# A two-layer graph network's edge stage: edge data loaded for 2 and for 8 chunks at a time, and a loop body of 16 chunks

## Chip, core and metric

The kernel runs on one core of a Trainium2 chip. The time is that of one execution on the device, in microseconds (us); the number that counts is the median of three runs.

## What is computed

Two layers over a graph with 6250 nodes and 206250 edges, sorted by their target node. A node has 160 values, 64 scalars and 32 vectors of 3. Cut to what matters (layer 0; layer 1 differs in its scales, has relu for silu and no `alpha` and counts):

```python
h = silu(edge_scalars @ Wfc1);  w = h @ Wfc2                 # per edge: 192 weights
f0, f1 = x0 @ Wl1_0 * a, einsum('num,uv->nvm', x1, Wl1_1) * a  # per node: the table
e0, e1 = f0[edge_src], f1[edge_src]                          # gathered by edge
sh0, sh1 = edge_attr_sh[:, :1], edge_attr_sh[:, 1:4]         # the harmonics
mid0 = w0 * e0 * sh0
mid1 = w3 * einsum('eum,em->eu', e1, sh1)
mid2 = w1[:, :, None] * e0[:, :, None] * sh1[:, None, :]
mid3 = w2[:, :, None] * e1 * sh0[:, :, None]
n0..n3 = segment sums of mid0..mid3 over edge_dst            # means in layer 0
x = layernorm(x + sc + alpha * (concat(n0..n3) @ Wl2))       # layer 1 the same way
```

## The kernel before

The edges are cut into 403 chunks of 512, each of 4 tiles of 128 edges; the nodes into 49 tiles of 128. There are three stages: a head that makes `table0` (the node values times the first weights) from 13 quads of node tiles and stores it in DRAM; layer 0 over the 403 chunks, with the work of a node tile put in once every 8 chunks, which stores `table1` and `resid1`; layer 1 over the same chunks, which stores the output.

Each engine has its own queue and runs the steps in the order written; semaphores tie them together. For chunk c:

- SP (SyncE) starts the loads: `attr` (32 rows of 1 KB in layer 0, 10 rows of 2 KB in layer 1), `src` (the source index of each edge, 128 x 4 numbers, 16 bytes a row) and `sph` (the harmonics, 128 rows of 64 bytes). Each has a ring of 4 slots (RING), and each load waits until the data of chunk c-4 in its slot is used: `fc1_done` for `attr`, `rows_in` for `src`, `hot_ready` for `sph`. SP also loads and stores the node tiles.
- POOL (GpSimd) gathers, in four indirect DMAs of 128 rows, the table's rows named by `src` into `rows` (4 slots). It waits for `prod_done` (products of chunk c-4) and for `src_in`.
- PE (TensorE) computes fc1(c), fc2(c-1) and the window sums of c-2; ACT (ScalarE) the activation between them.
- DVE (VectorE) waits for the rows, spreads the harmonics (`sh_vec`, `hot`), multiplies (`prod`) and adds the sums of c-3 into `acc`.

The order is written by `over_steps`: the first 40 steps (HEAD) are written out, then a loop has a body of 8 steps (BODY) and 45 rounds, then the rest is written out. Step s holds chunk s and those parts of a node tile that are due: the table of numbers LOAD, STAGE, ... STORE says how many steps behind its base a tile's part comes (the base of tile n is 8 (n + 3), and 398 and 403 for the last two). POOL has nothing in a layer but the gathers; the first of layer 1 waits for all tiles of `table1`.

The lines to follow: L490 the gather, L370, L374 and L378 the loads of `attr`, `src` and `sph`, L387 to L404 node loads and stores, L343 and L350 a quad's load and store, L1115 fc1, L774 the first use of gathered rows, L817 the last product.

## Time and profile before

| | |
|---|---|
| median of three runs | 4138.98 us (4138.7 to 4143.3) |
| the profiled execution | 4145.17 us, its span 4143.4 us |
| PE, DVE, POOL busy | 87%, 82%, 75% |
| gathers on POOL | 3224, 950 ns on average |
| edge loads issued by SP | 2418 (806 each of `attr`, `src`, `sph`) |
| granted TensorE clock | 0.975 |

The profile is one execution; its rows give the engine, the line, the operation, what it writes and reads, the count, the busy time and mean, and how long the engine stood idle before it and what ended that. A high share of busy time does not tell who sets the pace: the waits do. SPq is SP's queue: its time is that of issuing a transfer, not of moving it.

### The profile page before, as it was taken

What the parts mean: (1) busy time and instruction counts of PE and PEld (TensorE: products, weight loads), DVE (VectorE), ACT (ScalarE), POOL (GpSimd) and SP (SyncE); (2) the same over time, 40 slices, a digit from 0 to 9 for tenths busy, and PEclk for the clock granted to TensorE, in tenths of its full rate; (3) what the DMA queues carried; (4) which work ended last, traced back from release to release, by engine and by line L of the source; (5) the groups of instructions that cost most, each with busy time, mean ns of one, the idle gap of its engine ahead of it and who ended that gap; (6) DMA issues with size and microseconds to landing.
All of it is one profiled execution on the core that took longest, in us unless ns stands there. A gap on an engine that the chain in (4) does not pass through costs nothing. (4 is left out here: it accounts for less than half of the span.)

```text
span 4143.4 us, 99030 instructions
## 1 busy us (share of the span) xinstructions
PE 3604.2 (87%) x24044; PEld 2894.9 (70%) x24044; DVE 3414.6 (82%) x12542; ACT 670.5 (16%) x1322; POOL 3095.1 (75%) x3248
## 2 busy tenths in 40 slices
PE   7888988898888889989878988888888888888887
PEld 6667766676667667767766767777777776777776
DVE  5788888888888888888867888888888888888887
ACT  1011211111121111112111111111111111111111
POOL 6777777777777777777757777777777777777776
PEclk8999999999999999999989999999999999999999
DMA  5333333333333333333323333333333333333332
GB/s 138 76 83 82 82 82 82 84 82 82 82 82 82 82 83 82 82 81 83 84 58 74 76 75 76 77 75 76 76 76 77 75 76 76 76 76 76 76 75 66
DMA packets 471117, 330.12 MB, mean 80 GB/s; under 512 B 300929, under 2 KB 412992, under 8 KB 471052
## 3 DMA queue, kind: packets, MB, share of 16 engines
q0 software_dynamic: 155280, 264.50, 27.2%
q1 hardware_dynamic: 314412, 63.63, 7.9%
q10 hardware_dynamic: 1360, 1.24, 0.1%
q8 instruction: 27, 0.44, 0.0%
q14 instruction: 38, 0.31, 0.0%
HBM read 312.94 MB, written 16.06 MB: 79 GB/s over the span
## 5 line engine op out<-in xcount | busy, mean ns | idle before, releaser
L490 POOL DMA_INDIRECT rows<-table,src x3224 | 3064.4, 950 | 1029.1 <-issue 872.0
L1150 PE MATMUL bank<-hot,prod 128*128 128x96 f32 x6448 | 1396.3, 298 | 443.5 <-DVE acc L837 434.4
L1150 PEld LDWEIGHTS bank<-hot,prod 128*128 128x128 f32 x6448 | 989.4, 193 | 697.5 <-DVE prod L817 465.2
L1152 PE MATMUL bank<-hot,prod 128*128 128x48 f32 x6448 | 1127.2, 257 | 0.0
L1152 PEld LDWEIGHTS bank<-hot,prod 128*128 128x128 f32 x6448 | 988.5, 194 | 0.0
L564 ACT ACTIVATE hidden<-bank 128x256 f32<-128x256 f32 (+1 forms) x806 | 395.1, 490 | 3138.5 <-PE bank L1115 3122.8
L774 DVE TENSOR_TENSOR sh_vec<-rows,sph 128x384 f32<-128x384 f32 x806 | 449.7, 558 | 448.9 <-DMA rows<-table,src 439.9
L809 DVE TENSOR_TENSOR prod<-bank,rows 128x256 f32<-128x256 f32 x1612 | 674.7, 419 | 105.3 <-PE bank L1132 2.6
L1115 PE MATMUL bank<-attr,fc1w 128*128 128x256 f32 (+1 forms) x1612 | 733.8, 538 | 2.9 <-ACT hidden L564 2.5
L1132 PEld LDWEIGHTS bank<-fc2w,hidden 100*128 100x128 f32 x3224 | 557.3, 193 | 207.2 <-issue 207.2
L1128 PE MATMUL bank<-fc2w,hidden 128*128 128x384 f32 x1612 | 614.3, 506 | 0.0
L1132 PE MATMUL bank<-fc2w,hidden 100*128 100x192 f32 x3224 | 599.9, 329 | 0.0
L813 DVE TENSOR_TENSOR prod<-bank,rows 128x192 f32<-128x192 f32 x1612 | 558.3, 346 | 0.0
L779 DVE TENSOR_REDUCE sh_dot<-sh_vec 128x128 f32<-128x384 f32 x806 | 471.9, 585 | 0.0
L768 DVE TENSOR_TENSOR hot<-hot,sph 128x384 f32<-128x384 f32 x806 | 444.1, 551 | 0.0
L1128 PEld LDWEIGHTS bank<-fc2w,hidden 128*128 128x128 f32 x1612 | 321.6, 200 | 139.7 <-issue 13.8
L817 DVE TENSOR_TENSOR prod<-bank,sh_dot 128x64 f32<-128x64 f32 x1612 | 343.2, 213 | 0.0
L1115 PEld LDWEIGHTS bank<-attr,fc1w 128*128 128x128 f32 (+1 forms) x1612 | 229.0, 182 | 27.4 <-ACT hidden L564 4.5
L789 DVE TENSOR_TENSOR hot<-iota,dst_rel 128x96 f32<-128x96 f32 x806 | 207.8, 258 | 29.9 <-PE bank L1156 4.1
L835 DVE TENSOR_TENSOR acc<-acc,bank 64x72 f32 x806 | 187.7, 233 | 11.2
L837 DVE TENSOR_TENSOR acc<-acc,bank 32x24 f32 x806 | 149.9, 186 | 11.2
L1156 PE MATMUL bank<-hot,ones 128*1 128x24 f32 x3224 | 147.1, 184 | 0.0
(109 smaller groups left out, 1540.0 us busy)
## 6 DMA issues: line engine op xcount, KB each, us to landing
rows<-table,src POOLq DMA_INDIRECT x3224
attr<-in_attr SPq DMA_DIRECT2D x403, 32.0 KB
src<-in_src SPq DMA_DIRECT2D x806, 2.0 KB
sph<-in_sph SPq DMA_DIRECT2D x806, 8.0 KB
attr<-in_attr SPq DMA_DIRECT2D x403, 20.0 KB
x_in_t<-in_xt SPq DMA_DIRECT2D x49, 96.0 KB, 2.7
x_in<-in_x SPq DMA_DIRECT2D x49, 80.0 KB, 2.3
table<-maps SPq DMA_DIRECT2D x49, 80.0 KB, 1.6
```

What stands on the lines that cost most here:

```text
L490: return nc.gpsimd.indirect_dma_start(out=rows[:, k, t, :], out_offset=None, in_=d[f"table{l}"][0:NT * P, :], in_offset=bass.IndirectOffse ...
L564: return nc.scalar.activation(hidden[0:n, h, 0:COLS[l]], hid_ps[0:n, 0:COLS[l]], h_func[l], scale=h_scale[l])
L768: return nc.vector.tensor_tensor(hot[:, h, :, 0:SPH, :], hot[:, h, :, SPH:SPH + 1, :].broadcast_to([P, TILES, SPH, WIN]), sph[:, slot, :, ...
L774: return nc.vector.tensor_tensor(sh_vec[:, h, :, :, :], rows[:, slot, :, MUL0:FEAT].rearrange("p t (m u) -> p t m u", m=VEC), sph[:, slot, ...
L779: return nc.vector.tensor_reduce(sh_dot[:, h, :, :], sh_vec[:, h, :, :, :].rearrange("p t m u -> p t u m"), AX.X, ALU.add)
L809: nc.vector.tensor_tensor(out[:, :, 0:C_AT].rearrange("p t (s u) -> p t s u", s=2), w[:, :, 0:2 * MUL0].rearrange("p t (s u) -> p t s u", ...
L813: nc.vector.tensor_tensor(out[:, :, C_AT:D_AT].rearrange("p t (m u) -> p t m u", m=VEC), w[:, :, C_AT:C_AT + MUL1].unsqueeze(2).broadcast_ ...
L1115: return mm(hid_ps[0:n, 0:COLS[l]], fc1w[l][:, :], attr[:, slot, 0:COLS[l]], start=True, stop=True)
L1128: return mm(ps[:, 0:2 * WNUM], hidden[:, h, q * P:(q + 1) * P], fc2w[0][:, :, :].rearrange("p b n -> p (b n)"), start=True, stop=True)
L1132: last = mm(ps[:, t * WNUM:(t + 1) * WNUM], hidden[0:H[1], h, e:e + P], fc2w[1][:, 0, :], start=True, stop=True)
L1150: mm(ps[:, 0:AB_COLS], p[:, 0:C_AT], o[:, 0:SPH, :].rearrange("p b w -> p (b w)"), start=(t == 0), stop=last, skip_group_check=True)
L1152: done = mm(ps[:, AB_COLS:COUNT_COLS], p[:, C_AT:PROD], o[:, 0:SPH + 1:SPH, :], start=False, stop=last, skip_group_check=True)
```

## The change

`src` and `sph` are loaded for 8 chunks in one transfer each (`load_group`), `attr` for 2 (`load_pair`), each into one of two buffers. A pair waits for fc1 of the chunk before it by three (`fc1_done`), a group for the products of the group before the last (`prod_done`, chunk c-9). The bytes stay, and so do the pieces: 16 bytes of `src` and 64 of `sph` for each partition and chunk. The first two groups and pairs of layer 0 are started in the head, those of layer 1 just ahead of the last tile's store. The loop's body has 16 steps, 48 are written out ahead of it, and 22 rounds follow. Stores of node tiles are one step later. The general path behind it (for edges outside their windows, not run here) takes the new buffers too.

```diff
 BODY = 8
-HEAD = 5 * BODY
+ROUND = 2 * BODY
+HEAD = 3 * ROUND
 BEHIND = 3
+PAIR = 2
...
-    head = min(HEAD, C // BODY * BODY)
-    n_bodies = (C - head) // BODY
+    head = min(HEAD, C // ROUND * ROUND)
+    n_rounds = (C - head) // ROUND
     base = [BODY * (n + BEHIND) for n in range(NT - 2)]
     base += [max(base[-1] + 6, C - 5), max(base[-1] + 11, C)]
-    assert head + BODY * n_bodies <= base[NT - 2] + 4
+    assert head + ROUND * n_rounds <= base[NT - 2] + 4
...
-    STORE = (17, 14)
+    STORE = (18, 15)
+    n_pairs, n_groups = -(-C // PAIR), -(-C // BODY)
+    assert n_pairs % 2 == 0
...
-        attr = sb("attr", [P, RING, CHUNK])
-        src = sb("src", [P, RING, TILES], i32)
-        sph = sb("sph", [P, RING, TILES, SPH])
+        attr = sb("attr", [P, 2, PAIR, CHUNK])
+        src = sb("src", [P, 2, BODY, TILES], i32)
+        sph = sb("sph", [P, 2, BODY, TILES, SPH])
...
+        def rows_landed(l, c, k):
+            each, slot = 16 * TILES // RING, ring(l, k)
+            return c * each + each * (l * C - slot + RING)
+        def pair_buf(l, k):
+            return (l * n_pairs + k // PAIR) % 2
+        def pair_loads(l, c, k):
+            return 4 * (c - k % PAIR) + (8 * l * n_pairs + 16 - 8 * pair_buf(l, k))
+        def group_buf(l, k):
+            return (l * n_groups + k // BODY) % 2
+        def group_loads(l, c, k):
+            return (c - k % BODY) + (8 * l * n_groups + 16 - 8 * group_buf(l, k))
...
             for s in range(head):
-                step(s, s % BODY, at_step(s))
-            if n_bodies:
-                with eng.Fori(0, n_bodies) as i:
-                    for k in range(BODY):
+                step(s, s % ROUND, at_step(s))
+            if n_rounds:
+                with eng.Fori(0, n_rounds) as i:
+                    for k in range(ROUND):
                         def tile(off, k=k):
                             if (k - off) % BODY:
                                 return None
-                            return i + ((head + k - off) // BODY - BEHIND)
-                        step(i * BODY + (head + k), k, tile)
-            for s in range(head + BODY * n_bodies, last + 1):
-                step(s, s % BODY, at_step(s))
+                            return i * (ROUND // BODY) + ((head + k - off) // BODY - BEHIND)
+                        step(i * ROUND + (head + k), k, tile)
+            for s in range(head + ROUND * n_rounds, last + 1):
+                step(s, s % ROUND, at_step(s))
...
-            def edge_loads(l, at, k):
-                one = bass.ds(at, 1)
-                return ((attr[0:(2 - l) * K1[l], k, 0:COLS[l]],
-                         d[f"attr{l}"][one, :, :].rearrange("o k e -> (o k) e")),
-                        (src[:, k, :], d["src"][one, :, :].rearrange("o p t -> (o p) t")),
-                        (sph[:, k, :, :].rearrange("p t m -> p (t m)"),
-                         d["sph"][one, :, :].rearrange("o p e -> (o p) e")))
-            def load_edges(l, c, k):
-                g, slot = chunk_no(l, c), ring(l, k)
-                at = held(sp, c)
+            def attr_load(l, at, n, b, i):
+                return (attr[0:(2 - l) * K1[l], b, i:i + n, 0:COLS[l]],
+                        d[f"attr{l}"][bass.ds(at, n), :, :].rearrange("c k e -> k c e"))
+            def src_load(at, n, b):
+                return src[:, b, 0:n, :], d["src"][bass.ds(at, n), :, :].rearrange("c p t -> p c t")
+            def sph_load(at, n, b):
+                return (sph[:, b, 0:n, :, :].rearrange("p c t m -> p c (t m)"),
+                        d["sph"][bass.ds(at, n), :, :].rearrange("c p e -> p c e"))
+            def load_pair(l, c, k):
+                n = min(PAIR, C - c) if isinstance(c, int) else PAIR
+                g, b = chunk_no(l, c), pair_buf(l, k)
                 if reached(g, RING):
-                    sp.wait_ge(fc1_done, g - 3)
+                    sp.wait_ge(fc1_done, g - 1 if l == 1 and isinstance(c, int) and c == 0 else g - 2)
                     sp.sem_inc(turn["sp"])
-                loads_of = edge_loads(l, at, slot)
-                sp.dma_start(*loads_of[0]).then_inc(attr_in[slot], 16)
-                if reached(g, RING):
-                    sp.wait_ge(rows_in[slot], slot_loads(g - RING, slot, 16 * TILES))
+                sp.dma_start(*attr_load(l, held(sp, c), n, b, 0)).then_inc(attr_in[b], 16)
+            def load_group(l, c, k):
+                n = min(BODY, C - c) if isinstance(c, int) else BODY
+                g, b = chunk_no(l, c), group_buf(l, k)
+                if reached(g, ROUND):
+                    early = l == 1 and isinstance(c, int) and c == 0
+                    sp.wait_ge(prod_done, 2 * (n_groups - 2) * BODY if early else 2 * (g - BODY))
                     sp.sem_inc(turn["sp"])
-                sp.dma_start(*loads_of[1]).then_inc(src_in[slot], 16)
-                if reached(g, RING):
-                    sp.wait_ge(hot_ready, g - 3)
-                    sp.sem_inc(turn["sp"])
-                sp.dma_start(*loads_of[2]).then_inc(sph_in[slot], 16)
+                sp.dma_start(*src_load(held(sp, c), n, b)).then_inc(src_in[b], 16)
+                sp.dma_start(*sph_load(held(sp, c), n, b)).then_inc(sph_in[b], 16)
...
-            first_early = max(0, n_quads - 9)
             for q in range(n_quads):
                 if q + QUAD_SLOTS < n_quads:
                     load_quad(q + QUAD_SLOTS)
                 store_quad(q)
-                if 0 <= q - first_early < RING:
-                    load_edges(0, q - first_early, q - first_early)
-            early = min(RING, n_quads - first_early)
+                if q == max(0, n_quads - 9):
+                    load_group(0, 0, 0)
+                if q == max(0, n_quads - 7):
+                    load_pair(0, 0, 0)
+                    load_pair(0, PAIR, PAIR)
+                if q == max(0, n_quads - 3):
+                    load_group(0, BODY, BODY)
             for l in range(2):
                 def step(c, k, tile):
-                    if in_range(c, C) and reached(c, early if l == 0 else RING):
-                        load_edges(l, c, k)
+                    if k % PAIR == 0 and in_range(c, C) and reached(c, 2 * PAIR):
+                        load_pair(l, c, k)
+                    if k % BODY == 0 and in_range(c, C) and reached(c, 2 * BODY):
+                        load_group(l, c, k)
                     if tile(LOAD) is not None:
                         if l == 1 and isinstance(c, int) and tile(LOAD) == 0:
                             sp.wait_ge(res_stored[0], 16 * (NT - 1))
                             sp.wait_ge(res_stored[1], 16)
                         load_node(l, tile(LOAD))
                     if l == 0 and isinstance(c, int) and tile(STORE[0] - 1) == NT - 1:
-                        for e in range(RING):
-                            load_edges(1, e, e)
+                        for e in range(0, 2 * PAIR, PAIR):
+                            load_pair(1, e, e)
+                        for e in range(0, 2 * BODY, BODY):
+                            load_group(1, e, e)
...
             def gather(l, c, k):
-                g, slot = chunk_no(l, c), ring(l, k)
+                g, slot, b = chunk_no(l, c), ring(l, k), group_buf(l, k)
                 if reached(g, RING):
                     pool.wait_ge(prod_done, 2 * (g - 3))
-                pool.wait_ge(src_in[slot], slot_loads(g, slot))
+                pool.wait_ge(src_in[b], group_loads(l, c, k))
                 pool.sem_inc(turn["pool"])
                 for t in range(TILES):
-                    gather_tile(l, slot, t).then_inc(rows_in[slot], 16)
+                    gather_tile(l, slot, b, k % BODY, t).then_inc(rows_in[slot], 16)
...
             def spreads(l, c, k):
-                g, h, slot = chunk_no(l, c), half(l, k), ring(l, k)
-                dve.wait_ge(rows_in[slot], slot_loads(g, slot, 16 * TILES))
-                dve.wait_ge(sph_in[slot], slot_loads(g, slot))
-                sh_times(h, slot).then_inc(vec_made, 1)
+                g, h, slot, b, i = chunk_no(l, c), half(l, k), ring(l, k), group_buf(l, k), k % BODY
+                dve.wait_ge(rows_in[slot], rows_landed(l, c, k))
+                dve.wait_ge(sph_in[b], group_loads(l, c, k))
+                sh_times(h, slot, b, i).then_inc(vec_made, 1)
                 dve.wait_ge(hot_made, g + 1)
-                spread_hot(h, slot).then_inc(hot_ready, 1)
+                spread_hot(h, b, i).then_inc(hot_ready, 1)
...
             def fc1(l, c, k):
-                g, slot = chunk_no(l, c), ring(l, k)
+                g, b = chunk_no(l, c), pair_buf(l, k)
                 if reached(g, 1):
                     pe.wait_ge(hidden_ready, g)
-                pe.wait_ge(attr_in[slot], slot_loads(g, slot))
-                fc1_mm(l, slot).then_inc(fc1_done, 1)
+                pe.wait_ge(attr_in[b], pair_loads(l, c, k))
+                fc1_mm(l, b, k % PAIR).then_inc(fc1_done, 1)
```

What now stands where. On SP, the start of the loop of layer 0 before (`ISA` is a wait, a register's or a semaphore's instruction):

```order
L370 ISA [waits fc1_done]
L370 DMA attr<-in_attr0 32x256
L372 ISA
L374 ISA [waits rows_in0]
L374 DMA src<-in_src 128x4
L378 ISA [waits hot_ready]
L378 DMA sph<-in_sph 128x16
L367 REGISTER_ALU
L370 ISA [waits fc1_done]
L370 DMA attr<-in_attr0 32x256
```

and after:

```order
L391 ISA [waits fc1_done]
L391 DMA attr<-in_attr0 32x2x256
L399 ISA
L401 ISA [waits prod_done]
L401 DMA src<-in_src 128x8x4
L402 ISA
L402 DMA sph<-in_sph 128x8x16
L391 ISA [waits fc1_done]
L391 DMA attr<-in_attr0 32x2x256
```

The three loads of a chunk became one pair and, in each eighth chunk, two group loads right behind it; seven chunks of eight have no `src` or `sph` load.

On SP, between the stores of the last two tiles of layer 0, before:

```order
L404 DMA resid1<-res_out 128x160 [waits res_ready]
L370 DMA attr<-in_attr1 10x512 [waits fc1_done]
L374 DMA src<-in_src 128x4 [waits rows_in3]
L378 DMA sph<-in_sph 128x16 [waits hot_ready]
L370 DMA attr<-in_attr1 10x512 [waits fc1_done]
...
L378 DMA sph<-in_sph 128x16 [waits hot_ready]
L401 DMA table1<-maps 128x160 [waits maps_ready]
```

and after:

```order
L428 DMA resid1<-res_out 128x160 [waits res_ready]
L391 DMA attr<-in_attr1 10x2x512 [waits fc1_done] x2
L401 DMA src<-in_src 128x8x4 [waits prod_done]
L402 DMA sph<-in_sph 128x8x16
L401 DMA src<-in_src 128x8x4 [waits prod_done]
L402 DMA sph<-in_sph 128x8x16
L425 DMA table1<-maps 128x160 [waits maps_ready]
```

Twelve loads of four chunks became six loads of sixteen chunks (four, for the attributes). In the head, on SP, the loads for layer 0 stood one chunk behind each of the stores of quads 4 to 7; they now stand behind those of quads 4 (group), 6 (two pairs) and 10 (group), which at its end reads:

```order
L362 DMA hidden<-in_xt 96x2x512 [waits table_mm]
L369 DMA table0<-rows 128x4x160 [waits pair_act,pair_dve]
L362 DMA prod<-in_xt 96x2x128 [waits table_mm]
L369 DMA table0<-rows 128x4x160 [waits pair_act,pair_dve] x2
L401 DMA src<-in_src 128x8x4
L402 DMA sph<-in_sph 128x8x16
```

## Rows read from the trace of the kernel before

**Rows 1.** The page, busy time and share of the span by engine.

```profile
PE 3604.2 (87%) x24044; PEld 2894.9 (70%) x24044; DVE 3414.6 (82%) x12542; ACT 670.5 (16%) x1322; POOL 3095.1 (75%) x3248
```

**Rows 2.** Waits: engine, line, waited for: us in total, times, longest us.

```profile
POOL rows L490 <- issue: 872.0, 2862, 0.3
DVE sh_vec L774 <- DMA rows<-table,src: 439.9, 632, 9.9
POOL rows L490 <- DVE prod L817: 109.1, 358, 0.3
```

**Rows 3.** Timeline, POOL, first and last gathers: start, us, engine, line, operation.

```profile
51.19 1.04 POOL L490 DMA_INDIRECT rows<-table,src  x1 [19.82 <-DMA table<-rows]
...
2077.11 0.95 POOL L490 DMA_INDIRECT rows<-table,src  x1 [0.30 <-issue]
2105.64 0.94 POOL L490 DMA_INDIRECT rows<-table,src  x1 [27.59 <-DMA table<-maps]
...
4123.91 0.95 POOL L490 DMA_INDIRECT rows<-table,src  x1 [0.30 <-issue]
```

**Rows 4.** Windows in both layers, line L490 alone: us, busy us (count), clock, DMA.

```profile
60.00:2070.00 2010.00, 1522.99 (x1599) 0.97 0.37 82
2110.00:4120.00 2010.00, 1521.21 (x1605) 0.99 0.33 76
```

**Rows 5.** Timelines of POOL and of SP, around 2009 us.

```profile
2008.91 0.95 POOL L490 DMA_INDIRECT rows<-table,src  x1 [0.30 <-issue]
2010.17 0.94 POOL L490 DMA_INDIRECT rows<-table,src  x1 [0.31 <-issue]
...
2009.21 0.33 SPq L374 DMA_DIRECT2D src<-in_src  x1
```

**Rows 6.** The same around 2020 us.

```profile
2020.17 1.32 POOL L490 DMA_INDIRECT rows<-table,src  x1 [0.30 <-issue]
...
2019.85 0.36 SPq L374 DMA_DIRECT2D src<-in_src  x1
```

**Rows 7.** Timelines of four engines: fc1 of 381, products of 380, gather of 384.

```profile
1964.82 0.70 PE L1115 MATMUL bank<-attr,fc1w 128*128 128x256 f32 x2
...
1965.84 0.34 SPq L370 DMA_DIRECT2D attr<-in_attr  x1
...
1965.98 0.94 POOL L490 DMA_INDIRECT rows<-table,src  x1 [0.30 <-issue]
...
1971.66 0.21 DVE L817 TENSOR_TENSOR prod<-bank,sh_dot 128x64 f32<-128x64 f32 x1
...
1982.43 0.95 POOL L490 DMA_INDIRECT rows<-table,src  x1 [0.30 <-DVE prod L817]
```

**Rows 8.** Timelines of SP and PE at the end of the head.

```profile
38.14 0.38 SPq L350 DMA_DIRECT2D table<-rows  x1
38.56 0.50 SPq L370 DMA_DIRECT2D attr<-in_attr  x1
...
40.14 0.57 SPq L343 DMA_DIRECT2D hidden<-in_xt  x1
...
44.30 0.49 PE L1106 MATMUL bank<-nodew,hidden 96*128 96x128 f32 x2 [1.05 <-DMA hidden<-in_xt]
```

**Rows 9.** Timelines of ACT and SP between the layers: last maps, loads, store.

```profile
2101.49 0.53 ACT L613 ACTIVATE maps<-bank,node_a 128x320 f32<-128x320 f32 x1 [1.64 <-PE bank L1193]
...
2102.20 0.35 SPq L378 DMA_DIRECT2D sph<-in_sph  x1
2103.01 0.34 SPq L401 DMA_DIRECT2D table<-maps  x1
```

**Rows 10.** The page: DMA queues (packets, MB, share), slowest landing of a load.

```profile
q1 hardware_dynamic: 314412, 63.63, 7.9%
...
q8 instruction: 27, 0.44, 0.0%
q14 instruction: 38, 0.31, 0.0%
...
prod<-in_xt SPq DMA_DIRECT2D x8, 384.0 KB, 5.8
```

More of the change, by code:

```diff
@@ L163, in build @@
         table0_stored = [sem(f"table0_stored{k}") for k in range(RING)]
-        attr_in = [sem(f"attr_in{k}") for k in range(RING)]
-        src_in = [sem(f"src_in{k}") for k in range(RING)]
-        sph_in = [sem(f"sph_in{k}") for k in range(RING)]
+        attr_in = [sem(f"attr_in{k}") for k in range(2)]
+        src_in = [sem(f"src_in{k}") for k in range(2)]
+        sph_in = [sem(f"sph_in{k}") for k in range(2)]
         rows_in = [sem(f"rows_in{k}") for k in range(RING)]
@@ L450, in general @@
                         sp.sem_inc(turn["sp"])
-                        for dst, source in edge_loads(l, at, 0):
+                        for dst, source in (attr_load(l, at, 1, 0, 0), src_load(at, 1, 0), sph_load(at, 1, 0)):
                             sp.dma_start(dst, source).then_inc(gen_loaded, 16)
```

30 lines of the change are left out of this document (14 added, 16 removed).

## The prediction

> **What bounds the kernel now.** I read the busy shares first, then the waits, then POOL's own order of time, and SP's beside it.
>
> The busy shares point at TensorE (87%) and VectorE (82%), with POOL at 75% [rows 1]. That is misleading, and the waits show it. POOL's idle time before its gathers is put down to "issue" 2862 times and to VectorE 358 times, and neither is ever longer than 0.3 us [rows 2]. A gather is followed by the next one after the same 0.30 us whether or not a semaphore stood between them. VectorE, on the other hand, waits 439.9 us for rows that POOL's gathers bring [rows 2], and TensorE waits for VectorE. So POOL sets the pace: 3224 gathers, one after the other, of 0.946 us and 0.305 us between them, 1.251 us each.
>
> The four ends of the two layers close the sum [rows 3]. The first gather starts at 51.19. Layer 0 has 1612 gathers, from 51.19 to 2078.06. Then 27.6 us without a gather, until the last stored tile of `table1` has landed. Layer 1 runs from 2105.64 to 4124.86, and 18.5 us of tail follow: 51.2 + 2026.9 + 27.6 + 2019.2 + 18.5 = 4143.4, the whole span. The time can change only in the head, in the pause between the layers, in the tail, or through the step of 1.251 us.
>
> The step is not quite constant. (2077.11 - 51.19) / 1611 is 1.2576 us in layer 0, (4123.91 - 2105.64) / 1611 is 1.2528 us in layer 1 [rows 3]. Against 1.251 that is 10.6 and 2.9 us, 13.5 us in all; the windows say the same, 952 ns a gather in layer 0 and 948 ns in layer 1 [rows 4]. Where does it come from? A `src` load issued at 2009.21, 0.30 us after a gather started, leaves the next one at 0.94 us [rows 5]. One issued at 2019.85, 0.32 us before a gather starts, goes with a gather of 1.32 us [rows 6]. This is a pattern, not a pair: I counted 95 gathers that had a `src` load in that phase, 10.5 us too long together, 0.11 us on average, 0.145 where the load was well inside and 0.38 at most; in the other phase some 600 loads cost nothing. `sph`, attribute and node loads issued in the harmful phase cost nothing measurable. So it goes with the `src` load, whose pieces are the smallest (16 bytes a row).
>
> **What the change does, part by part.**
>
> *Fewer issues on SP.* Of 2418 edge loads 608 are left. SP is on no path inside the layers, since POOL never waits for `src` (above). Worth 0 by itself; what hides it is POOL's step.
>
> *Does the new gating make POOL wait?* A group's `src` for chunk c is now issued when SP has passed the wait for fc1 of chunk c-3, and products of chunk c-9. For chunk 384, fc1 of 381 ends at 1965.52, SP issues right behind it (the attribute load at 1965.84 waits for that same matmul), and POOL's first gather of 384 starts at 1982.43 [rows 7]: 16.6 us. Two earlier issues and the slowest landing of the page, 5.8 us [rows 10], fit in with 10 us to spare. So 0. TensorE needs a pair of attributes three chunks, 15 us, after it is asked for; 0 too. The stores moved from step 17 to 18 (14 to 15 in layer 1) are needed by nobody for a further chunk; queued behind them are attribute pairs with that same margin.
>
> *Loops of 16 chunks.* On POOL the gap is 0.30 us at a loop's edge as elsewhere, so half the edges give nothing. On VectorE the loop body of layer 0 grows from 277 to 560 instructions, registers and waits counted. A delay there first eats the 10.6 us by which products of chunk 380 (end at 1971.87) are ahead of the gather of 384 that needs them [rows 7], then the idle 18% of VectorE [rows 1], 0.9 us a chunk. Cost 0; the rival below says when not.
>
> *The `src` loads beside the gathers.* Two groups a layer are loaded while no gather runs, 49 a layer run beside them: 98 in place of some 800. The 10.5 us go. What comes? SP's loads in that place would be the attribute pair at about 1965.84 and `src` some 0.6 us behind, at about 1966.45, 0.5 us after the gather of 1965.98 [rows 7]. That is close to the harmless phase [rows 5], but the group has eight times the pieces. By the mean of SP's queue (7.9% of 16 engines for 314412 packets [rows 10], 17 ns a packet) the 2048 pieces of `src` and `sph` keep an engine busy for 2.1 us, and `src` alone for about half of it, so it reaches the end of one gather, rarely two. The bounds: 0 (it ends in time, or it is the number of loads that counts and they stay in phase) and 0.38 us (the row of 1.32). I take 0.145 us once a group, since a long burst covers a gather's end whole: 98 x 0.145 = 14.2. The term is +14.2 - 10.5 = +3.7 us, from -13.5 to +26.7.
>
> *Head.* TensorE waits 1.05 us at 44.30 for a quad's data whose load was issued at 40.14; SP issued three edge loads from 38.56 in front of it [rows 8]. The changed SP has none at that place, so the load can go 1.6 us sooner, and the wait of 1.05 goes; then TensorE itself is next. The second group is issued two stores later, where SP waited anyway. -1.0 us, from -1.1 to +1.
>
> *The pause between the layers.* ScalarE has the last maps at 2102.02, but SP is still issuing twelve edge loads and stores them at 2103.01 [rows 9]. Six are left. A 512-row store was issued in 0.38 us, the 32-row attribute load behind it in 0.50 [rows 8], so an issue hardly grows with its rows, and SP is free in time: -0.9 us. If it did grow with the rows, four loads of 8 x 0.35 us would end at 2109.3: +6.3.
>
> *Tail.* Nothing in it changes: 0.
>
> Sum: +3.7 - 1.0 - 0.9 = +1.8 us. The span would be 4145.2. The profiled execution took 4145.17, 1.8 more than its span, and the median of the runs is 6.2 us below it, 4138.98. With the same distance the forecast is 4138.98 + 1.8 = **4140.8 us**.
>
> **The rivals.**
>
> *The big `src` loads miss the gathers' ends.* For it: in the place of [rows 7] the phase is near the harmless one, and the phase is the same in each round, since all engines follow POOL. Against it: the burst is eight times as long. -10.5 - 1.9 = -12.4: 4126.6 us; 4123.6 if all of the 13.5 us goes.
>
> *The big loads cost more than the small ones (the slower side).* The place is the last third of a gather, once each eight chunks, the price between two gathers of 0.145 us and one of 0.38 a group: 28.4 or 37.2 us instead of 14.2, so 4155.0 or 4163.8. It decides (slower by over 0.2%) from 0.21 us a group on. For it: the cost seems to go with 16-byte pieces under way at a gather's end, and there are more at once. Against it: I see no load but `src` that does it, so the mechanism is not known, and it may be the issue that counts.
>
> *VectorE has to fetch its loop anew in each round.* In the trace all code came in 27 + 38 packets [rows 10], too few for 90 rounds of any engine: bodies of 277 instructions stay. Whether 560 stay, no row shows. One wait of up to 5.8 us a round hides under the 10.6. Only if each of five pieces of the body were waited for, at say 3.5 us (an estimate between the page's quick and slow landings), 17.5 us a round would exceed the 14.4 us of idle time in 16 chunks, by 3.1 us x 44 rounds: 4277 us. The Trainium skill, "Advanced Engine Details and Errata", section "ISA Cache", gives 32 KB for this (128 KB on TensorE), in two lines of 16 KB or 256 instructions; by that rule 560 instructions don't fit, and fetches would come back in each round. The trace agrees with 16 KB for one queue (0.44 MB in 27) and has 8 KB for the other (0.31 MB in 38).
>
> **How the numbers follow.** 0.2% is 8.3 us, about what a measurement of this kernel can tell from no change. Forecast (same) 0.44; miss (faster) 0.28; dear loads (slower) 0.24; code (slower) 0.04. That makes faster 0.28, same 0.44, slower 0.28. The range runs from near the miss to near the dear end, 4125 to 4162; outside it I leave the code rival and the ends of both others.
>
> **What would show it.** In the changed profile: POOL's waits for `src` stay under a microsecond, else the gating step is wrong. First gather at about 50.2; pause of about 26.7. The busy time of the gathers in 60:2070 and 2110:4120: by the forecast 2 us more than before over both, by the miss about 10 less, by the dear loads 15 to 25 more. The long gathers should stand once each eight chunks, behind the `src` load. Instruction packets far above 65 would show code being fetched in the loops; if VectorE's delay then reached POOL, POOL's wait for products would pass 0.3 us. The forecast is wrong if the extra time per group is under 0.04 or over 0.21 us.

## The result, and the profile of the changed kernel

The changed kernel takes 4170.88 us (median of 4 runs, 4166.34 to 4171.08) against 4139.82 for the kernel before beside it (4138.70 to 4143.30). The ratio is 1.0071, 95% interval 1.0056 to 1.0086. It is slower by 31 us, where 4140.8 was forecast, and outside the range.

The profiled execution took 4166.34, the quickest of the four, with a span of 4164.5. Every line answering to the trace of before is 30 higher in the code (the gather is L520, sh_vec L804, the spread of hot L798, the first sum into acc L859). The page first: the queues (packets, MB, share), which answer to [rows 10], and the group of the gathers (busy, mean ns; idle).

```profile
q1 hardware_dynamic: 286658, 63.51, 7.6%
q14 instruction: 297, 2.43, 0.2%
q8 instruction: 35, 0.57, 0.1%
```

Waits (us in total, times, longest), which answer to [rows 2]:

```profile
DVE sh_vec L804 <- DMA rows<-table,src: 309.0, 418, 9.7
DVE acc L859 <- issue: 125.6, 47, 3.2
POOL rows L520 <- DVE prod L847: 91.1, 299, 0.3
```

POOL's first and last gathers, as [rows 3], and the two windows of line L520, as [rows 4]:

```profile
49.86 1.04 POOL L520 DMA_INDIRECT rows<-table,src  x1 [18.34 <-DMA table<-rows]
...
2083.53 0.95 POOL L520 DMA_INDIRECT rows<-table,src  x1 [0.30 <-issue]
2111.11 1.38 POOL L520 DMA_INDIRECT rows<-table,src  x1 [26.64 <-DMA table<-maps]
...
4145.07 0.95 POOL L520 DMA_INDIRECT rows<-table,src  x1 [0.30 <-issue]
```

```profile
60.00:2070.00 2010.00, 1525.03 (x1593) 0.93 0.34 82
2110.00:4120.00 2010.00, 1524.21 (x1592) 0.95 0.31 75
```

The same sum as in the prediction closes again. The head is 1.3 us shorter (49.86 for 51.19) and the pause 0.95 (26.64 for 27.59). The starts of layer 0 span 2033.67 us instead of 2025.92, those of layer 1 2033.96 instead of 2018.27: +7.75 and +15.69. The tail is 18.5 as before. Together +21.2; the spans differ by 21.1 (4164.5 and 4143.4). So the whole loss of the profiled execution is in the step from gather to gather, and it is not in waits of POOL: none is over 0.3 us. The gathers themselves are longer. Counted over the trace, 137 of the 3224 gathers were over 20 ns longer than 0.946 us before, 15.6 us together; now it is 247, with 39.5 us: 23.9 us more, as much as the steps grew. The other three executions took about 5 us more than the profiled one; where, no trace shows.

Two things are new: q14 has 297 packets for 38, and VectorE waits for "issue" once a round, 2.7 to 3.2 us, where it waited 0.2 us at most. Both are seen at one edge of the loop. VectorE first (start, us, line, operation, idle before):

```profile
1104.76 0.22 DVE L847 TENSOR_TENSOR prod<-bank,sh_dot 128x64 f32<-128x64 f32 x1
1108.00 0.17 DVE L859 TENSOR_TENSOR acc<-acc,bank 64x24 f32 x1 [3.02 <-issue]
...
1109.78 0.56 DVE L804 TENSOR_TENSOR sh_vec<-rows,sph 128x384 f32<-128x384 f32 x1
1110.25 0.55 DVE L798 TENSOR_TENSOR hot<-hot,sph 128x384 f32<-128x384 f32 x1
1110.72 0.59 DVE L809 TENSOR_REDUCE sh_dot<-sh_vec 128x128 f32<-128x384 f32 x1
```

and POOL beside it:

```profile
1107.92 0.94 POOL L520 DMA_INDIRECT rows<-table,src  x1 [0.30 <-issue]
1109.16 0.94 POOL L520 DMA_INDIRECT rows<-table,src  x1 [0.30 <-issue]
1110.41 1.21 POOL L520 DMA_INDIRECT rows<-table,src  x1 [0.30 <-issue]
1111.93 0.95 POOL L520 DMA_INDIRECT rows<-table,src  x1 [0.30 <-issue]
```

VectorE stands still for 3.02 us, takes up its work without waiting for anything, and 2.4 us later one gather takes 1.21 us. This repeats: in each of the 15 rounds from 785 to 1916 us the gather at this place was long, by 0.10 to 0.37 us, and with it three to five others of the 64 in the round, together 0.75 us a round; in the same stretch of the kernel before it is 0.39 us in 64 gathers. In 400 to 2000 us the trace has 119 packets of 8 KB on q14, six a round, and before it had none.

What the long gather has in common with all others that are long: it *starts* (1110.41) while VectorE works on the spread of hot (1110.25 to 1110.80). That is the second half of what had to be tested.

### The profile page after: what moved, and what is told of

Same layout as the page of the kernel before. It is cut to its first block and busy times, and to the rows that moved or that the text cites. A ratio compares the mean times of both kernels' runs of the same rounds, so it can differ in the third digit from the quotient of the medians.

```text
span 4164.5 us, 90957 instructions
## 1 busy us (share of the span) xinstructions
PE 3688.8 (89%) x24044; PEld 3011.9 (72%) x24044; DVE 3410.2 (82%) x12542; ACT 670.9 (16%) x1322; POOL 3118.9 (75%) x3248
## 3 DMA queue, kind: packets, MB, share of 16 engines
q14 instruction: 297, 2.43, 0.2%
## 5 line engine op out<-in xcount | busy, mean ns | idle before, releaser
L520 POOL DMA_INDIRECT rows<-table,src x3224 | 3088.0, 958 | 1026.5 <-issue 889.5
L1180 PE MATMUL bank<-hot,prod 128*128 128x96 f32 x6448 | 1417.4, 303 | 399.5 <-DVE acc L867 393.2
L1180 PEld LDWEIGHTS bank<-hot,prod 128*128 128x128 f32 x6448 | 1040.3, 200 | 594.1 <-DVE prod L847 257.3
L1182 PE MATMUL bank<-hot,prod 128*128 128x48 f32 x6448 | 1159.7, 263 | 0.0
L1182 PEld LDWEIGHTS bank<-hot,prod 128*128 128x128 f32 x6448 | 1027.7, 201 | 0.0
L1145 PE MATMUL bank<-attr,fc1w 128*128 128x256 f32 (+1 forms) x1612 | 768.2, 560 | 2.9 <-ACT hidden L594 2.5
L1162 PEld LDWEIGHTS bank<-fc2w,hidden 100*128 100x128 f32 x3224 | 574.1, 198 | 220.7 <-issue 200.7
L804 DVE TENSOR_TENSOR sh_vec<-rows,sph 128x384 f32<-128x384 f32 x806 | 450.7, 559 | 314.2 <-DMA rows<-table,src 309.0
L1158 PE MATMUL bank<-fc2w,hidden 128*128 128x384 f32 x1612 | 639.4, 523 | 0.0
L1162 PE MATMUL bank<-fc2w,hidden 100*128 100x192 f32 x3224 | 614.7, 335 | 0.0
L798 DVE TENSOR_TENSOR hot<-hot,sph 128x384 f32<-128x384 f32 x806 | 444.5, 552 | 0.0
L1158 PEld LDWEIGHTS bank<-fc2w,hidden 128*128 128x128 f32 x1612 | 335.0, 208 | 151.1 <-issue 29.6
L859 DVE TENSOR_TENSOR acc<-acc,bank 64x24 f32 x806 | 130.5, 162 | 131.5 <-issue 125.6
```

The lines of the kernel that those rows point to most:

```text
L520: return nc.gpsimd.indirect_dma_start(out=rows[:, slot, t, :], out_offset=None, in_=d[f"table{l}"][0:NT * P, :], in_offset=bass.IndirectOf ...
L798: return nc.vector.tensor_tensor(hot[:, h, :, 0:SPH, :], hot[:, h, :, SPH:SPH + 1, :].broadcast_to([P, TILES, SPH, WIN]), sph[:, b, i, :, ...
L804: return nc.vector.tensor_tensor(sh_vec[:, h, :, :, :], rows[:, slot, :, MUL0:FEAT].rearrange("p t (m u) -> p t m u", m=VEC), sph[:, b, i, ...
L1145: return mm(hid_ps[0:n, 0:COLS[l]], fc1w[l][:, :], attr[:, b, i, 0:COLS[l]], start=True, stop=True)
L1158: return mm(ps[:, 0:2 * WNUM], hidden[:, h, q * P:(q + 1) * P], fc2w[0][:, :, :].rearrange("p b n -> p (b n)"), start=True, stop=True)
L1162: last = mm(ps[:, t * WNUM:(t + 1) * WNUM], hidden[0:H[1], h, e:e + P], fc2w[1][:, 0, :], start=True, stop=True)
```

## The experiments

Theory: VectorE's code of 16 chunks is fetched anew in each round, VectorE loses 3 us, and while it catches up its operations lie elsewhere against POOL's gathers, some of which are then held. It has three steps: that it is VectorE's loop; that its delay is what matters, not the fetch; and that certain operations hold a gather. Rivals: the grouped transfers themselves (the prediction's dear loads), the fetch's own traffic, any further work on VectorE, and TensorE's granted clock, which fell from 0.975 to 0.937 with the change. Ratios are to the kernel before, run beside each on the same chip; its median was 4141.74 beside the first four, then 4149.49 (the next four), 4143.29 (three) and 4154.74 (the last four).

### Which part of the change costs

Four kernels take the change apart. Three are the kernel before, with a body size of its own for each engine and single loads as before:

```diff
+HEADS = {8: 40, 16: 48}
+BODY_OF = {'sp': 16, 'pool': 16, 'act': 16, 'dve': 16, 'pe': 16}
...
-        def over_steps(eng, step, last):
+        def over_steps(eng, name, step, last):
...
+            body = BODY_OF[name]
```

All engines at 16:

> The kernel before (single loads, 3 for each chunk) with the loop bodies of 16 chunks alone, on all engines. Theory F (code): VectorE's body of 16 chunks is fetched anew in each round, VectorE falls behind the rows, and its operations with two SBUF inputs then meet the starts of gathers and lengthen them: 4160 to 4173 us, some 300 instruction packets instead of 65, gathers 950 to about 957 ns on average. Theory L (loads): the group loads lengthen the gathers: within 4 us of the kernel before, 4136 to 4144, whatever the code does.

Only VectorE (`'dve': 16`, the others 8):

> The kernel before with the body of 16 chunks on VectorE alone, the other four engines keep 8. Theory F: the same 4160 to 4173 us and some 300 packets, since only VectorE's code is too long. Rival: it is TensorE's loop (its granted clock fell from 0.975 to 0.937) or SP's; then 4136 to 4144.

All but VectorE:

> The kernel before with bodies of 16 chunks on SP, POOL, ScalarE and TensorE, and 8 on VectorE. Theory F: 4136 to 4144 us, about 65 packets. Rival (TensorE's or SP's loop): 4160 to 4173.

The fourth is the changed kernel with groups of 4 chunks and bodies of 8, so grouped loads without the long loop:

```diff
-ROUND = 2 * BODY
-HEAD = 3 * ROUND
+ROUND = BODY
+HEAD = 5 * ROUND
+GROUP = 4
```

> The changed kernel with sources and harmonics for 4 chunks at a time instead of 8, so that a body of 8 chunks is enough; attributes for 2 as in the change. Theory F: the loss is gone, and the head's and the pause's 1.0 and 0.9 us show: 4134 to 4141 us. Theory L: 200 groups run beside gathers instead of 98, so the loss stays or grows: 4155 to 4190.

| kernel | us, median | ratio, 95% interval |
|---|---|---|
| all at 16 | 4177.58 | 1.0084, 1.0067 to 1.0101 |
| VectorE alone at 16 | 4172.89 | 1.0074, 1.0057 to 1.0091 |
| all but VectorE at 16 | 4143.52 | 1.0004, 0.9994 to 1.0013 |
| grouped loads, body of 8 | 4140.81 | 0.9995, 0.9985 to 1.0004 |

VectorE's body alone brings all of the loss (all at 16 came out 5 us above the theory's range, the other three inside theirs), and loads in groups of 4 bring none. The page and the waits go with it. VectorE alone at 16:

```profile
q14 instruction: 298, 2.44, 0.2%
...
DVE acc L833 <- issue: 131.6, 47, 3.3
DVE sh_vec L778 <- DMA rows<-table,src: 315.9, 474, 9.9
```

All but VectorE at 16, with as many waits at the same place, and none long:

```profile
q14 instruction: 43, 0.35, 0.0%
...
DVE sh_vec L778 <- DMA rows<-table,src: 433.6, 626, 9.9
DVE acc L833 <- issue: 9.5, 47, 0.2
```

The other engines' bodies of 16 chunks stay: the other queue of code, q8, has 35 packets for 27, and of the 35 only one falls between 400 and 2000 us.

### Is it the fetch or the delay?

The kernel before, bodies of 8, with a stall made of two sums at the head of each round:

```diff
+            def pad():
+                for i in range(2):
+                    nc.vector.tensor_reduce(pad_out[:, i : i + 1], dst_rel[:, 0:1536], AX.X, ALU.add)
...
                 def step(c, k, tile):
+                    if k == 0 and in_range(c, C):
+                        pad()
```

> The kernel before with its loops of 8 chunks, and at the head of each round VectorE does two sums over 128x1536 (one SBUF input, about 1.8 us each, results used by nobody), so that it falls 3.4 us behind, as long as the code fetch stalls it in the changed kernel (3.2 us), but twice as often, and with no code fetched (q14 stays at about 40 packets). Theory D (the stall costs by its delay: VectorE catches up, out of step with the gathers, and its two-input products hold some of them): +30 to +70 us, 4170 to 4210, the mean gather at 956 to 970 ns. Rival T (it is the fetch's own transfers, on the DMA engines that serve the gathers, that cost): 4136 to 4150, mean gather 950 to 952.

4226.66 us, ratio 1.0186 (1.0169 to 1.0203): +77 us, more than the theory's range, on its side. No code is fetched, the stall is 3.40 us, and the gathers have grown by 24 ns each (page, timeline, page):

```profile
q14 instruction: 38, 0.31, 0.0%
```

```profile
1122.53 3.40 DVE L786 TENSOR_REDUCE pad_out<-dst_rel 128x1 f32<-128x1536 f32 x2
```

```profile
L491 POOL DMA_INDIRECT rows<-table,src x3224 | 3141.7, 974 | 1033.5 <-issue 902.9
```

A stall without a fetch does it, so the fetch's traffic isn't needed. The mean gather of 974 ns is over the theory's 956 to 970 too. Twice as many stalls cost 2.5 times what the changed kernel loses: with one each eight chunks VectorE has hardly caught up when the next one comes (it waits for rows at 203 chunks of 806).

### Does VectorE's place against the gathers matter?

The kernel before with a small sum in each chunk, ahead of sh_vec (128x256, then 128x128), or behind the last product (128x128):

```diff
+            def pad():
+                nc.vector.tensor_reduce(pad_out[:, :], pad_in[:, :], AX.X, ALU.add)
...
                 dve.wait_ge(sph_in[slot], slot_loads(g, slot))
+                pad()
                 sh_times(h, slot).then_inc(vec_made, 1)
```

> The kernel before, with one extra VectorE sum per chunk (one SBUF input, 128x256, about 0.33 us by the rows of like reductions) between the wait for rows and the product sh_vec; its result is used by nobody. Theory L (a gather that starts while a VectorE operation with two SBUF inputs is under way is held until that operation ends): before, sh_vec and the spread of hot start 0.05 to 0.2 us into a gather and end about 1.03 us later, just ahead of the next start at 1.25 us. Moved by 0.33 us they end 0.15 to 0.3 us behind it, one gather of each chunk is held that long: +120 to +210 us, 4260 to 4350, and the mean L490 gather grows from 950 to about 995 ns. Rival P (GpSimd sets the pace, VectorE's extra 0.33 us lies in its idle time of 0.55 us a chunk ahead of sh_vec): 4136 to 4150, the gather stays at 950 ns, and the idle time ahead of the first operation on the rows shrinks by 0.3 us a chunk.

> The kernel before, with the extra VectorE sum ahead of sh_vec at half the width (128x128, about 0.2 us), the result used by nobody. Theory L: the two products then end 0 to 0.2 us behind the next gather's start: +30 to +120 us, 4170 to 4260, between the kernel before and the one with 128x256. Rival P (VectorE's time is covered): 4136 to 4148.

> The kernel before, with the same extra VectorE sum (128x128, about 0.2 us a chunk), but behind the last product of the chunk instead of ahead of sh_vec. VectorE does the same work as in the run with the sum ahead. Theory L: sh_vec still starts on the arrival of the rows, in the harmless place, for most chunks; VectorE has 0.2 us less to catch up with after its node work, so some more chunks drift: 4140 to 4165, and clearly below the run with the sum ahead. Rival B (any more work on VectorE costs, wherever it is): as long as the run with the sum ahead, within 0.3%.

| sum | us, median | ratio, 95% interval |
|---|---|---|
| ahead, 128x256 | 4228.35 | 1.0189, 1.0168 to 1.0209 |
| ahead, 128x128 | 4194.18 | 1.0108, 1.0091 to 1.0125 |
| behind, 128x128 | 4164.13 | 1.0035, 1.0023 to 1.0046 |

The order is the theory's, and the same work costs three times as much ahead of the products as behind them. The size ahead was overrated (79 us for 120 to 210, a mean gather of 975 ns for 995); the other two are inside their ranges. The profiled execution of the last took 4150.51, 14 us under its median; where the others lost more, no trace shows. The waits of the first show why VectorE's work is covered and yet costs: it still waits for rows 437 times,

```profile
DVE pad_out L787 <- DMA rows<-table,src: 255.2, 437, 9.8
POOL rows L492 <- DVE prod L824: 196.9, 646, 0.3
```

POOL never waits for products over 0.3 us, and in 675 of the 806 chunks a gather starts inside the spread of hot; 603 of these gathers were held. Here 1153.19 lies between 1153.06 and 1153.61:

```profile
1152.26 0.42 DVE L787 TENSOR_REDUCE pad_out<-pad_in 128x1 f32<-128x256 f32 x1
1152.60 0.55 DVE L777 TENSOR_TENSOR sh_vec<-rows,sph 128x384 f32<-128x384 f32 x1
1153.06 0.55 DVE L771 TENSOR_TENSOR hot<-hot,sph 128x384 f32<-128x384 f32 x1
...
1151.93 0.95 POOL L492 DMA_INDIRECT rows<-table,src  x1 [0.30 <-issue]
1153.19 1.25 POOL L492 DMA_INDIRECT rows<-table,src  x1 [0.30 <-issue]
```

Such pairs, taken from all of a trace, give a law. For gathers that start during the spread of hot, in the kernel with the 128x128 sum behind the products (ns, means; the rows with two gathers or more):

| the spread began before the gather | spread ends after the gather's start | gather longer by | gathers |
|---|---|---|---|
| 50 to 100 | 476 | 349 | 4 |
| 100 to 150 | 433 | 306 | 15 |
| 150 to 200 | 376 | 249 | 2 |
| 200 to 250 | 319 | 191 | 13 |
| 250 to 300 | 280 | 153 | 12 |
| 300 to 350 | 217 | 89 | 26 |
| 350 to 400 | 178 | 51 | 30 |
| 400 to 450 | 125 | 4 | 24 |
| 450 to 500 | 74 | -2 | 34 |

The gather is longer by the time to the operation's end less 127 ns, or by nothing. Over the 99 gathers with more than 160 ns to go, the difference is 127.2 ns with a standard deviation of 2.0. Over eight kernels that have the two products as they were (the kernel before, the changed one, six experiments), 1626 of 1668 such gathers are within 15 ns of the law. In the other 42 the spread began under 28 ns before the gather; these gathers weren't held, and the spread took 0.59 to 0.62 us there, for 0.55. That is no sharp edge: ten more gathers had the spread begun 23 to 27 ns before them and were held in full, by 0.39 to 0.41 us. Each gather starts 1.25 us after the last; sh_vec and the spread together take 1.03 us. In the kernel before, sh_vec mostly starts on the arrival of rows, 0 to 0.3 us into a gather (642 of 756 chunks inside the loops), and both end in time. In the changed kernel that is 459 of 756, since it waits for rows only 418 times (632 in [rows 2]).

### Does the kind of operation matter?

Both operations made one-input multiplications in the changed kernel, with a 128x256 sum ahead of them so that VectorE's work stays about the same, code fetches included (319 packets on q14; below, the spread's part of the edit):

```diff
-                return nc.vector.tensor_tensor(
+                return nc.vector.tensor_scalar(
                     hot[:, h, :, 0:SPH, :],
                     hot[:, h, :, SPH:SPH + 1, :].broadcast_to([P, TILES, SPH, WIN]),
-                    sph[:, b, i, :, :].unsqueeze(3).broadcast_to([P, TILES, SPH, WIN]), ALU.mult)
+                    0.5, None, ALU.mult)
```

> The changed kernel (loops of 16, grouped loads), with VectorE's two products of two SBUF inputs, sh_vec and the spread of hot, replaced by multiplications by a constant (one SBUF input each, same outputs in shape and place, so the harmonics are left out of the result), and a sum of one input over 128x256 ahead of them, so that VectorE has about the same work. The code fetch and its stall stay (q14 about 297 packets, 47 stalls of about 3 us). Theory L (the stall costs only because two-input operations then hold gathers): the mean gather is back at 947 to 949 ns and the time at 4120 to 4138, below even the kernel before. Rival R (it is the recovery of VectorE's lost time, whatever it runs, or the fetch itself): 4155 to 4172, mean gather 955 or more.

4154.96 us, ratio 1.0027 (1.0016 to 1.0037): far above the theory's range and at the lower edge of the rival's, which begins at 4155. The mean gather, 953 ns for 958, lies between the two. So "two-input" was wrong in the theory. The number of inputs is thus not what decides: gathers that start in a one-input multiplication were held by the same law, only that it ends sooner. All 115 with more than 160 ns to go and an operation begun over 50 ns before them are within 15 ns of it (233 ns to the end, 104 ns longer, on average). What lengthened no gather were sums (TENSOR_REDUCE) and operations with an input from the banks. (In this kernel alone some 30 gathers that started in such an operation, or in none, were 21 to 60 ns longer; in each a one-input multiplication began about 0.5 us into the gather.) In the kernel with stalls 257 gathers began inside the long sums, with 975 ns to go on average, and were 1 ns longer. So both operations were made into sums over as many elements (sh_vec's part of the edit):

```diff
-                return nc.vector.tensor_tensor(
-                    sh_vec[:, h, :, :, :], rows[:, slot, :, MUL0:FEAT].rearrange("p t (m u) -> p t m u", m=VEC),
-                    sph[:, b, i, :, 1:SPH].unsqueeze(3).broadcast_to([P, TILES, VEC, MUL1]), ALU.mult)
+                return nc.vector.tensor_reduce(
+                    red_out[:, 4:8], rows[:, slot, :, MUL0:FEAT], AX.X, ALU.add)
```

In the changed kernel, and in the kernel before:

> The changed kernel with sh_vec and the spread of hot each replaced by a sum of one SBUF input over the same 128x384 elements into 4 columns (the harmonics and sh_vec's content are left out of the result, hot and sh_vec hold constants). VectorE's code fetches and stalls stay (q14 about 297), its work grows by 0.05 us a chunk. Theory L (the class of operation holds gathers; sums were under way at hundreds of starts and never lengthened one): mean gather 947 to 949 ns, 4122 to 4138. Rival R (VectorE's late start itself costs): 4155 to 4172.

> The kernel before with the same replacement (both operations as sums, harmonics left out of the result), no code fetch. Theory L: mean gather 947 to 949 ns, 4124 to 4136, and within 5 us of the changed kernel with the same replacement: the whole difference between the two kernels hangs on the operations that hold gathers. Rival R: the two still differ by 20 us or more.

4139.22 us (0.9962, 0.9948 to 0.9976) and 4138.74 (0.9963, 0.9948 to 0.9977). Both are 1 to 3 us over their ranges, which took the kernel before at about 4139 us, where it took 4154.74 here; the equality of the two is the result. With the fetches still there, the changed kernel with the sums is as fast as the one before with them:

```profile
q14 instruction: 297, 2.43, 0.2%
...
L522 POOL DMA_INDIRECT rows<-table,src x3224 | 3057.8, 948 | 1028.0 <-issue 901.2
...
DVE acc L860 <- issue: 124.8, 45, 3.2
```

The kernel before with the same sums:

```profile
L492 POOL DMA_INDIRECT rows<-table,src x3224 | 3049.6, 946 | 1029.5 <-issue 886.7
```

Both kernels are 0.4% quicker than the kernel before, the share that held gathers take there. Over 20 ns longer than 0.946 us are 24 gathers (2.1 us together) and 14 (0.6 us), for 247 and 39.5 us in the changed kernel. (The profiled executions, 4137.67 and 4130.88, differ by more than the medians: in the first even an undisturbed gather took 949 ns, in the second 946. The other four executions of the second took 4138 to 4140.) This is the decisive pair: the stalls of 3 us are harmless by themselves, and so is the fetch. So is the clock: it was granted at 0.943 in the first and 0.978 in the second, and they take the same time.

### Can the order avoid it?

With the two products complete, only their place moved. The spread ahead of the wait for rows:

```diff
-                dve.wait_ge(rows_in[slot], slot_loads(g, slot, 16 * TILES))
                 dve.wait_ge(sph_in[slot], slot_loads(g, slot))
-                sh_times(h, slot).then_inc(vec_made, 1)
                 dve.wait_ge(hot_made, g + 1)
                 spread_hot(h, slot).then_inc(hot_ready, 1)
+                dve.wait_ge(rows_in[slot], slot_loads(g, slot, 16 * TILES))
+                sh_times(h, slot).then_inc(vec_made, 1)
```

> The kernel before, complete in its work, with the spread of hot ahead of the wait for rows and sh_vec alone behind it (the sources' and harmonics' loads stay single; the load of harmonics waits for sh_vec instead of the spread). Theory L: sh_vec starts on the rows' arrival and ends 0.5 us earlier in the gather than the pair did, so drift of up to 0.5 us no longer reaches the next start, and the spread falls at 0.2 to 0.4 us of another gather: the 11 us of lengthened gathers mostly go, 4128 to 4140, mean gather 947 to 949 ns. Rival W (the sum that follows sh_vec now waits for its completion, about 0.1 us a chunk, VectorE falls behind more often): 4140 to 4155.

> The changed kernel, complete in its work, with the same order on VectorE (spread of hot, wait for rows, sh_vec, sum). The stalls of code fetching stay (q14 about 297). Theory L: most of the 20 to 30 us goes, since both operations have 0.5 us more room: 4130 to 4150; some gathers stay held while VectorE catches up after each stall. Rival W (order matters little, VectorE's delay itself costs): 4160 to 4175.

4189.94 (1.0114, 1.0097 to 1.0131) and 4199.37 (1.0135, 1.0118 to 1.0152): both expectations fell, each by 50 us, and the rivals' ranges by 35 and 24 us. The law held, my place for the spread did not. It no longer follows the rows but VectorE's own work, and starts anywhere in a gather; in the first kernel 211 gathers were held in it, for 43 us. Then the spread behind the last product:

```diff
                         products(l, c, k, 1)
+                        dve.wait_ge(hot_made, chunk_no(l, c) + 1)
+                        spread_hot(half(l, k), ring(l, k)).then_inc(hot_ready, 1)
```

> The kernel before, complete in its work, with the spread of hot behind the chunk's last product instead of behind sh_vec. By the phases in the trace of before, sh_vec then runs alone at 0.1 to 0.7 us of a gather and the spread starts near 0.4 us of another, so both have 0.4 to 0.7 us to drift before they meet a start: theory L 4128 to 4140, mean gather 947 to 949 ns. Against it: the sum now waits for sh_vec's completion and TensorE gets hot 0.5 us later; as in the run with the spread first, VectorE's place may follow its own work instead of the rows: 4145 to 4190.

> The changed kernel, complete in its work, with the spread of hot behind the chunk's last product. Theory L with the place as in the run above: the stalls (q14 about 297) cost less, 4132 to 4155. Against it, as above: 4165 to 4200. In both cases the lengthened gathers are those that begin inside one of the two operations, held until 0.127 us before its end.

In the kernel before 4149.14 us, ratio 0.9988 (0.9979 to 0.9998), by 5.6 us quicker and just outside its interval, alone among twelve complete versions. The place was as worked out: the spread starts 0.3 to 0.5 us into a gather in 491 of 755 chunks, and 46 gathers begin inside it for 103 before. The gain was not: the theory's range (4128 to 4140, mean gather 947 to 949 ns) fell. The mean gather is 950 ns as before, and fewer gathers, 73 for 137, were held for longer each, 14.6 us together for 15.6. So the law accounts for 1 of the 5.6 us; where the rest comes from is not shown. In the changed kernel 4201.74 (1.0110, 1.0093 to 1.0127): more room per operation didn't help where VectorE is thrown off its place each round, against the theory's 4132 to 4155 and 2 us over the other range. There each of the two operations stands alone and can meet a start on its own (175 and 105 gathers held). It is some 16 us dearer than the changed kernel itself (1.0110 for 1.0071); its long gathers take 63.5 us for 39.5.

## Why the prediction was wrong

**The step that failed is "Loops of 16 chunks", cost 0.** Its cover, the 10.6 us by which products are ahead and VectorE's idle time, was there and did what it was said to do: POOL's wait for products stayed at 0.3 us. What it left out is that VectorE, while it uses that cover, works at other moments, and that POOL's gathers feel when. Where it put 0, the change lost 31 us, and "VectorE alone at 16" the same 31.

**The code rival had the event and missed its price.** It was given 0.04, since only waits long enough to use up all idle time seemed to count. Fetches do come back (297 packets for 38), but five of the six 8 KB pieces of a round come ahead of their use, and one wait of 2.7 to 3.2 us a round is left, not five of 3.5. By its own price that costs nothing; by the law above it costs 0.75 us of held gathers a round where there were 0.39 (785 to 1996 us). The rule of the Trainium skill, "Advanced Engine Details and Errata", section "ISA Cache" (32 KB for VectorE), spoke against the change and deserved more than 0.04. The Trainium skill, "Runtime: NRT & Kernel Launch", section "Instruction fetch mechanics", says that a taken branch to code outside the window waits for a fetch; the trace agrees, with 3.02 us in the row of 1108.00: at the loop's edge no instruction of VectorE starts between 1104.76 and 1106.96, and a packet of q14 starts at 1105.17. Counting against the 512 instructions that this section of the Trainium skill gives as an engine's store isn't enough: layer 1's body has 511, just under, and was fetched anew as layer 0's of 560. Whether it matters where in a piece the body begins, no run shows.

**The `src` term (+3.7) had the wrong cause.** The correlation was real, but `src` was issued when rows had arrived, and so was sh_vec. VectorE's rows of before, beside the gathers of [rows 5, 6], tell it:

```profile
2009.11 0.56 DVE L774 TENSOR_TENSOR sh_vec<-rows,sph 128x384 f32<-128x384 f32 x1 [0.69 <-DMA rows<-table,src]
2009.58 0.55 DVE L768 TENSOR_TENSOR hot<-hot,sph 128x384 f32<-128x384 f32 x1
...
2019.65 0.56 DVE L774 TENSOR_TENSOR sh_vec<-rows,sph 128x384 f32<-128x384 f32 x1 [0.72 <-DMA rows<-table,src]
2020.12 0.55 DVE L768 TENSOR_TENSOR hot<-hot,sph 128x384 f32<-128x384 f32 x1
```

The first spread ends at 2010.13, just ahead of the gather of 2010.17. The second began at 2020.12, and the gather of 2020.17 was held to within 127 ns of its end at 2020.67: 0.946 + 0.50 - 0.127 = 1.32 us, the row's own number. So the 10.5 us were never `src`'s to give back, and the 14.2 us put on the groups were priced by the same mistake. With loads in groups of 4 and short bodies the whole kernel, head and pause included, is 0.9 us quicker by the medians (0.9985 to 1.0004), and its long gathers still take 13.5 us for 15.6. In the changed kernel the gathers next behind the group's loads are 1.1 us too long, all 100 or so together. The dear and missing rivals fall with the cause they shared.

**What held.** Fewer issues and the gating: three waits of POOL are put down to `src`, none longer than the 0.3 us that stands before every gather. Head: first gather at 49.86 (about 50.2 forecast, -1.3 for -1.0). Pause: 26.64 (26.7 forecast), -0.95 for -0.9. Tail: 0. The matches of head and pause rest on one trace: over all traces here the first gather starts at 49.9 to 52.5 us with grouped loads and at 50.8 to 52.4 with single ones, and the pause is 26.4 to 28.1 for 27.0 to 30.9, so a gain of 1 us each isn't shown. The forecast's place was right too: the loss is in the step of 1.251 us. With VectorE's body at 8 the forecast of +1.8 us would have come near, by luck: groups of 4 gave -0.9 (-6 to +1.7), but the forecast's +3.7 and -10.5 were put on a cause that is not there. That both are 4140.8 in absolute time is chance; the kernel before took 4138.98 for the one and 4141.74 for the other.

## What to carry to other kernels

An engine with idle time is not free to be late if its operations and the bottleneck's meet in a shared resource: ask not only whether a delay is covered, but where the late operations then fall. When some instances of the pacing instruction are longer than others, line up their starts with every other engine, and distrust a cause that shares its trigger with another. Count the instructions of each engine's loop body before it is lengthened, and look for instruction packets inside the loop.

## What the hardware showed that I had not expected

- **A VectorE operation can hold a GpSimd gather of 128 rows that starts during it.** Held were gathers that began inside multiplications with all operands in SBUF (two inputs or one), or inside hot's comparison, the norm's x_row and res_out (one tile added to another); until the operation's end less 127 ns, by some 0.4 us at most for the spread. An operation that had only just begun held none, and how long that is depends on the operation: of the gathers at most 27 ns behind the spread's start 42 went free and 10 were held, hot's comparison held none that came under 40 ns behind its start, x_row none under 100 ns. Sums along a row (TENSOR_REDUCE) and operations with an input from the banks held none. The Trainium skill, "SBUF — State Buffer", section "Who interferes with whom", says that VectorE with two SBUF inputs, or in a 2-port mode, contends with GpSimd for one pair of ports, and that sums never do. The traces agree on sums and on two SBUF inputs, though by the same section of the Trainium skill two-input operations did not stall a DMA from GpSimd; the gather here is one, and was held by up to 0.41 us. The Trainium skill's other section on that page, "SBUF: two separate sides", has the whole instruction block, where the gather here goes on 127 ns before the end.
- **The other way round depends on the operation.** The two-input products took 0.55 us wherever they began in a gather, but for 0.58 to 0.63 us where the two began within some 40 ns of each other. The one-input multiplication, 0.35 us, was held when it began 0.53 to 0.77 us into a gather, and then ended 1.13 us after that gather's start. In the kernel with multiplications by a constant, the gather began at 1160.32:

```profile
1160.85 0.60 DVE L807 TENSOR_SCALAR sh_vec<-rows 128x384 f32<-128x384 f32 x1
...
1160.32 0.94 POOL L522 DMA_INDIRECT rows<-table,src  x1 [0.30 <-issue]
```

- **VectorE's loop code stays up to some size.** 277 and 254 instructions stay, 501 (layer 1 with all bodies at 16), 511, 549 and 560 don't; the code comes in pieces of 8 KB (2.43 MB in 297 packets). Sizes between 277 and 501 weren't tried.
